# Windowed attention in blocks of 32 queries and 64 keys, with work moved between engines

## The diff under test

- A block k is now two windows of 32 queries (tokens 32(k % 2) and 32(k % 2) + 64 of a tile of 128), each with 64 keys; 16 heads x 2 windows make 128 rows by 8 slots. The mask is narrower, and the odd blocks lose their padding.
- Maxima and sums are taken of 512 numbers a partition instead of 768, the maxima in one instruction instead of two. Two slots are transposed at once: At and Pt occur once a block instead of twice.
- Scores and values become twice as many matmuls: scores 32 queries by 64 keys, values 64 keys by 32 queries.
- For every second unit of q and k, VectorE adds the two parts of the rotation itself (with a second product in place in PSUM); GpSimd adds the others.
- Both rsqrt chains move from VectorE to GpSimd, as 12 instructions each.
- T and At share one PSUM bank, psT; psA is gone, and psO has two banks.
- The output weights w_o are loaded apart from the other weights of the tail, earlier in the list.
- All five lists are new.

```diff
-    PAIRS, BLK = HEADS // 2, 64
-    KEYS = WIN + BLK
-    NBLK = N // BLK
+    PAIRS, QB, KEYS = HEADS // 2, 32, 64
+    NBLK = 2 * TILES
...
+def rsqrt_simple(eng, ch, y, x, half, tmp, first, op):
+    def two(out, in0, a, b, op0, op1):
+        ch.link(eng.tensor_scalar(out, in0, float(a), float(b), op0, op1))
+    def times(out, in0, in1):
+        ch.link(eng.tensor_tensor(out, in0, in1, ALU.mult))
+    two(half, x, first, 0.5, op, ALU.mult)
+    two(y.bitcast(I32), half.bitcast(I32), -0.5, GUESS, ALU.mult, ALU.add)
+    times(tmp, y, y)
...
+    times(y, half, y)
...
+    def load_out(sp, layer):
+        wait(sp, s["f"], (layer * NB - 1) * 10 + 1)
+        sp.dma_start(w_o[:, :, :], c.ins["w_o1"][layer]).then_inc(s["wo"], 16)
+
     def load_tail(sp, layer):
         wait(sp, s["out"], layer * NB)
-        sp.dma_start(w_o[:, :, :], c.ins["w_o1"][layer]).then_inc(s["wf"], 16)
...
-    psA = c.ps("w_psA")
-    psS = [c.ps(f"w_psS{j}") for j in range(2)]
-    psO = c.ps("w_psO")
+    psS = c.ps("w_psS", (128, 2, 512))
+    psO = c.ps("w_psO", (128, 2, 512))
...
                 elif kind == "S":
+                    for c4 in range(4):
+                        for h in range(2):
+                            rows = slice(64 * h, 64 * h + QB)
+                            pe.matmul(psS[QB * c4:QB * c4 + QB, h, 0:4 * KEYS], c.ident_bf[rows, rows],
+                                      c.band_bf[rows, min(k, 1), :], start=True, stop=False, skip_group_check=True)
                     for g in range(2):
-                        for h in range(2):
...
+                        for n in range(2):
+                            at = QB * (e + 2 * n)
+                            slot = KEYS * (2 * g + n)
+                            for c4 in range(4):
+                                for h in range(2):
+                                    rows = slice(64 * h, 64 * h + 64)
+                                    last = pe.matmul(psS[QB * c4:QB * c4 + QB, h, slot:slot + KEYS],
+                                                     qT[t % 2][rows, 4 * g + c4, at:at + QB],
+                                                     kT[rows, 4 * g + c4, 128 * t + at:128 * t + at + KEYS], start=False,
+                                                     stop=True, skip_group_check=True)
                 elif kind == "At":
+                    if psT_free:
+                        pe.wait_ge(*psT_free[-1])
+                    psT_free.append((s["pte"], r * NBLK + k + 1))
...
-                        last = pe.transpose(psA[0:rows, 128 * q:128 * (q + 1)], pb[k % 2][:, 4 * j + q, :], c.ident[:, :])
+                        last = pe.transpose(psT[:, 128 * q:128 * (q + 1)],
+                                            pb[k % 2][:, 2 * q:2 * q + 2, :].rearrange("p a b -> p (a b)"), c.ident[:, :])
                 elif kind == "Av":
...
-                    for q in range(4):
-                        for g in range(2):
-                            head = 2 * (4 * g + q) + j
-                            last = pe.matmul(psO[64 * g:64 * g + 64, BLK * (4 * j + q):BLK * (4 * j + q + 1)],
-                                             vals[0:rows, head * DH:(head + 1) * DH],
-                                             pT[0:rows, 4 * j + q, BLK * g:BLK * (g + 1)], start=True, stop=True)
+                    for h in range(2):
+                        for c4 in range(4):
+                            for g in range(2):
+                                for n in range(2):
+                                    rows, head = slice(64 * n, 64 * n + 64), 2 * (4 * g + c4) + h
+                                    last = pe.matmul(psO[64 * g:64 * g + 64, n, QB * (4 * h + c4):QB * (4 * h + c4 + 1)],
+                                                     vals[rows, head * DH:(head + 1) * DH],
+                                                     pT[k % 2][rows, 2 * h + g, QB * c4:QB * c4 + QB], start=True, stop=True,
+                                                     skip_group_check=True)
...
                 elif kind == "AB":
...
+                    if j % 2 == 0:
+                        wait(dve, s["ad"], r * UD + i // 2)
+                        dve.wait_ge(s["sq"], r * UR + i + 1)
+                        dve.tensor_tensor(halves_of[0], src, tab[0], ALU.mult)
+                        dve.tensor_tensor(halves_of[1], src[:, :, ::-1, :], tab[1], ALU.mult).then_inc(s["ab"], 1)
+                    else:
+                        ch = Chain(dve, s_rope, 2, r * UD + i // 2)
+                        dve.wait_ge(s["sq"], r * UR + i + 1)
+                        ch.link(dve.tensor_tensor(halves_of[1], src[:, :, ::-1, :], tab[1], ALU.mult))
+                        ch.link(dve.tensor_tensor(src, src, tab[0], ALU.mult))
+                        ch.end()
+                        dve.tensor_tensor(flat, psP[j % 2][:, :], turned, ALU.add).then_inc(s["ab"], 1)
...
+                elif kind == "Ra":
+                    nn = nrm[k]
+                    ch = Chain(pool, s_norm, 12, r * 2 + k)
+                    pool.wait_ge(s["rs"], r * UR + 8 * k + 8)
+                    rsqrt_simple(pool, ch, nn[:, 1, :], nn[:, 0, :], nn[:, 2, :], nn[:, 3, :], 1e-24, ALU.max)
+                    ch.end()
```

More of the change, by code:

```diff
@@ L74, in rsqrt @@
     fused(y, half, 5 * BETA ** 2, y, ALU.add)
+def rsqrt_simple(eng, ch, y, x, half, tmp, first, op):
[6 more added lines that the diff above has]
+    times(tmp, y, y)
+    times(tmp, tmp, half)
+    two(tmp, tmp, -2.0, STEP_A, ALU.mult, ALU.add)
+    times(y, tmp, y)
+    times(tmp, y, y)
+    times(tmp, tmp, half)
+    c1 = 2 * BETA * STEP_C ** 2
+    two(half, tmp, c1, -10 / 3 * BETA, ALU.mult, ALU.add)
+    times(half, half, tmp)
+    two(half, half, c1, 5 * BETA ** 2, ALU.mult, ALU.add)
+    times(y, half, y)
 def norm_tokens(c, dve, ch, out, src, stats, mv, rs, eps, consts=None):
@@ L157, in shape_constants @@
     out["causal"] = by_tile(np.tril(np.ones((N, N), np.float32)))
-    qpos, kpos = np.tile(np.arange(64), 2)[:, None], np.arange(-32, 64)[None, :]
+    qpos, kpos = np.tile(np.arange(32), 4)[:, None], np.arange(-32, 32)[None, :]
     band = (qpos - kpos >= 0) & (qpos - kpos <= 32)
-    out["band"] = np.stack([np.tile(np.where(m, 0.0, -1e30), (1, 4)) for m in (band & (kpos >= 0), band)],
+    inner = np.where(band, 0.0, -1e30)
+    outer = np.where(band & (kpos >= 0), 0.0, -1e30)
+    out["band"] = np.stack([np.concatenate([edge, inner, edge, inner], 1) for edge in (outer, inner)],
                            axis=1).astype(np.float32)
@@ L212, in setup @@
     c.ident_bf = c.sb("ident_bf", [D, D], BF16, keep=True)
-    c.band_bf = c.sb("band_bf", [D, 2, 384], BF16, keep=True)
+    c.band_bf = c.sb("band_bf", [D, 2, 256], BF16, keep=True)
     cT = c.sb("m_cT", [D, 2, NB])
@@ L1530, in windowed_layers @@
     v = [c.tables_1[:, 1024 * t:1024 * (t + 1)] for t in range(2)] + [c.sb(f"w_v{t}", [128, HEADS * DH]) for t in (2, 3)]
-    v_even = [c.X[0:KEYS, 1024 * j:1024 * (j + 1)] for j in range(2)]
+    v_even = [c.X[:, 1024 * j:1024 * (j + 1)] for j in range(2)]
     x_dram = nc.dram_tensor("x_stream", (D, T), F32).ap()
     x_back = w_hi[:, 0, 0:T].bitcast(F32)
-    pb = [c.sb(f"w_pb{j}", [128, PAIRS, KEYS + WIN * j]) for j in range(2)]
+    pb = [c.sb(f"w_pb{j}", [128, PAIRS, KEYS]) for j in range(2)]
     mx = c.sb("w_mx", [128, PAIRS])
     sm = [c.sb(f"w_sm{j}", [128, PAIRS]) for j in range(2)]
-    pT = c.sb("w_pT", [128, PAIRS, 128])
+    pT = [c.sb(f"w_pT{j}", [128, 4, 128]) for j in range(2)]
     oT = c.sb("w_oT", [128, PAIRS, N])
@@ L1555, in windowed_layers @@
     s_ve = [c.sem(f"w_s_ve{j}") for j in range(2)]
-    s_norm, s_sum, s_f = (c.sem("w_s_chain_" + k) for k in ("norm", "sum", "tail"))
+    s_norm, s_stats, s_root, s_sum, s_rope = (c.sem("w_s_chain_" + k) for k in ("norm", "stats", "root", "sum", "rope"))
+    UD = UR // 2
     def load_scl(sp, layer):
@@ L1574, in loads @@
         sp.dma_start(x_dram, c.X[:, :]).then_inc(s["xst"], 16)
+        load_out(sp, 0)
         load_tail(sp, 0)
@@ new lines, in windowed_layers @@
+            P3.3- wo0-- S2.0- At0.0- V3.0- wo1-- T2.0- V3.1- P0.0 T2.1- S3.0- T2.2- P0.1 At1.0- Av0.0-
+            T2.3- tr-- P0.2 T3.0- P0.3 S4.0- At2.0- V0.0 T3.1- Av1.0- T3.2- S5.0- T3.3- V0.1 P1.0 At3.0-
+            P1.1 Av2.0- S6.0- At4.0- P1.2 back-- Av3.0- At5.0- P1.3 g0-- S7.0- Av4.0- V1.0 a0-- At6.0-
+            V1.1 P2.0 g1-- Av5.0- T0.0 P2.1 a1-- At7.0- Av6.0- T0.1 P2.2 g2-- T0.2 Av7.0-""",
+        "act": """
+            Xe3.0-- Te2.3-- Xe3.1-- Sq0.2- Te3.0-- Sq0.3- Ot0.0-- Pt2.0-- Xe4.0-- Te3.1-- Xe4.1--
+            Te3.2-- Ve0.0- Te3.3-- Ot1.0-- Ve0.1- Sq1.0- Xe5.0-- Xe5.1-- Sq1.1- Pt3.0-- Ot2.0-- xh0.0
+            Pt4.0-- Xe6.0-- Sq1.2- xn--- Xe6.1-- Pt5.0-- Sq1.3- Ot3.0-- gg0--- Xe7.0-- Ve1.0- Xe7.1--
+            Pt6.0-- Ot4.0-- Ve1.1- gg1--- Sq2.0- Te0.0- Ot5.0-- Sq2.1- Pt7.0-- Te0.1- Ot6.0-- Sq2.2-
```

(97 more changed lines are left out.)

72 lines of the change are left out of this document (29 added, 43 removed).

## The computation

```python
def local_attention(q, k, v):
    w = WINDOW                       # 32
    ...
    def look(t):
        p = jnp.pad(t, ((0, 0), (0, 0), (1, 0), (0, 0), (0, 0)))
        return jnp.concatenate([p[:, :, :nw], p[:, :, 1:]], axis=3)
    bk2, bv2 = (look(bk), look(bv))
    ...
    mask = (it < jb) | (it > jb + w) | (jb == -1)
    sim = jnp.einsum('bhwie,bhwje->bhwij', bq, bk2) * QK_SCALE
    sim = jnp.where(mask, -jnp.finfo(sim.dtype).max, sim)
    attn = jax.nn.softmax(sim, -1)
    out = jnp.einsum('bhwij,bhwje->bhwie', attn, bv2)
...
for i in range(DEPTH):               # 6
    x = attn_layer(shift_tokens(x), Wqkv[i], q_scale[i], k_scale[i], Wo[i]) + x
    x = ffn_layer(shift_tokens(x), ln_g[i], ln_b[i], W1[i], b1[i], W2[i], b2[i]) + x
```

## Baseline

| | |
|---|---|
| time, median of 3 runs | 2547.62 us (2533.65 to 2552.36) |
| the profiled execution's own time | 2536.73 us |
| its span | 2535.0 us |
| busy over the span | PE 92%, VectorE 79%, ScalarE 73%, GpSimd 50% |
| granted TensorE clock from 1040 to 2480 us | 0.99 to 1.00 of full |
| transposes of q and k from 1500 to 2100 us | 552, at 64 a round: 8.6 rounds, 69.6 us each |

### Its profile

How to read it: one execution, slowest core, us unless ns; L and a number is a source line. 1 busy time by engine, 2 the same in 40 slices (tenths; PEclk the granted TensorE clock), 3 DMA queues, 4 the chain that set the end, 5 groups by cost and what they waited for, 6 DMA issues and landing times.

```text
span 2535.0 us, 60549 instructions
## 1 busy us (share of the span) xinstructions
PE 2325.2 (92%) x22196; PEld 1663.6 (66%) x22196; DVE 2004.9 (79%) x4390; ACT 1850.2 (73%) x4176; POOL 1277.4 (50%) x1093
## 2 busy tenths in 40 slices
PE   6798689999966899999999999999999999999996
PEld 3476368888754666666666666666667666666762
DVE  2599477777777888888888898888888888888862
ACT  2255478888744788877888888887788788878772
POOL 0132010000005877776777777776777677766650
PEclk8899799999987999999999999999999999999997
DMA  2000112221002111012111111102111111111110
GB/s 86 9 2 1 44 69 75 75 75 67 27 22 77 35 30 38 25 39 56 41 39 33 52 41 27 39 25 56 41 39 39 50 35 33 27 51 44 25 29 21
DMA packets 37812, 103.90 MB, mean 41 GB/s; under 512 B 7953, under 2 KB 13393, under 8 KB 34705
## 3 DMA queue, kind: packets, MB, share of 16 engines
q1 hardware_dynamic: 37520, 100.04, 13.8%
HBM read 50.61 MB, written 2.23 MB: 21 GB/s over the span
## 4 chain that ended last, share of the span: by engine, by line
PE 40%; DVE 16%; ACT 4%; issue 3%; DMA 3%; POOL 3%; SPq 1%; DVEq 0%; ACTq 0%; POOLq 0%
PE w_psP L1766 12%; PE w_psO L1816 6%; PE w_psF L1713 4%; PE w_psA L1799 4%; PE w_psF L1734 4%; PE w_psT L1773 3%; PE w_psS L1789 3%; DVE w_rs L67 2%; DVE w_bb L1915 2%; DVE w_ab L1914 2%; DVE w_sm L1937 2%; PE w_psF L1738 2%; PE w_psS L1783 1%; DVE w_mx L1931 1%; DVE w_nrm L1921 1%
## 5 line engine op out<-in xcount | busy, mean ns | idle before, releaser
L2006 POOL TENSOR_TENSOR w_ab<-w_ab,w_bb 128x512 f32<-128x512 f32 x384 | 491.9, 1284 | 210.5 <-DVE w_bb L1915 210.4
L2011 POOL TENSOR_TENSOR w_ab<-w_ab,w_nrm 128x512 f32<-128x512 f32 x384 | 397.7, 1052 | 125.1 <-DVE w_nrm L67 125.1
L1866 ACT ACTIVATE w_pb<-w_psS,w_mx 128x96 f32<-128x96 f32 x1536 | 391.2, 360 | 3.3 <-DVE w_mx L1931 2.6
L1842 ACT ACTIVATE w_sq<-w_psP 128x512 f32<-128x512 f32 x384 | 232.0, 604 | 157.5 <-PE w_psP L1766 152.1
L2016 POOL TENSOR_TENSOR w_pb<-w_pb,w_sm 128x768 f32<-128x768 f32 x192 | 282.4, 1471 | 111.6 <-DVE w_sm L1938 111.6
L1766 PE MATMUL w_psP<-w_hi,w_xh 128*128 128x512 f32 x576 | 300.6, 522 | 24.8 <-DVE w_bb L1915 12.2
L1914 DVE TENSOR_TENSOR w_ab<-w_psP,w_tabs 128x512 f32<-128x512 f32 x384 | 263.1, 685 | 63.9 <-ACT w_sq L1842 56.9
L1931 DVE TENSOR_REDUCE w_mx<-w_psS 128x4 f32<-128x384 f32 x384 | 201.7, 547 | 115.5 <-PE w_psS L1789 115.5
L1873 ACT ACTIVATE w_pT<-w_psA 128x512 f32<-128x512 f32 (+1 forms) x384 | 233.0, 607 | 64.0 <-PE w_psA L1799 63.2
L1921 DVE TENSOR_REDUCE w_nrm<-w_sq 128x8 f32<-128x512 f32 x384 | 258.7, 674 | 5.9 <-ACT w_sq L1842 3.8
L1915 DVE TENSOR_TENSOR w_bb<-w_psP,w_tabs 128x512 f32<-128x512 f32 x384 | 261.3, 681 | 0.0
(11 more groups left out here) (300 smaller groups left out, 5094.8 us busy)
## 6 DMA issues: line engine op xcount, KB each, us to landing
e_gb<-gate_rows SPq DMA_DIRECT2D x16, 1024.0 KB, 4.7
X<-tables_layer SPq DMA_DIRECT2D x48, 256.0 KB, 3.5
X<-w_v SPq DMA_DIRECT2D x48, 256.0 KB, 3.1
e_raw<-in_w_moe SPq DMA_DIRECT2D x32, 256.0 KB, 5.2
w_raw<-in_w_qkv SPq DMA_DIRECT2D x20, 384.0 KB, 3.7
X<-tables_layer SPq DMA_DIRECT2D x48, 128.0 KB, 3.1
w_o<-in_w_o SPq DMA_DIRECT2D x6, 512.0 KB, 4.6
w_xs<-H SPq DMA_DIRECT2D x24, 128.0 KB, 2.2
```

Of the source, the lines that this page charges most:

```text
L1866: last = act.activation(pb[k % 2][:, 4 * j + q, WIN * (k % 2):], psS[j][:, q * KEYS:(q + 1) * KEYS], ACT.Exp, bias=mx[:, 4 * j + q:4 * j + ...
L2006: pool.tensor_tensor(a, a, bb[:, i % 2, :], ALU.add).then_inc(s["ad"], 1)
L2011: pool.tensor_tensor(a, a, nrm[k // 2][:, 1, 8 * (i % 8):8 * (i % 8) + 8].unsqueeze(2).to_broadcast([128, 8, DH]), ALU.mult).then_inc(s["n ...
```

## Expected

TensorE was taken to set the pace; 3.5 us from transposes plus 1 us of slack made 4.5 us a round, 108 us over 24 rounds, from 2547.6 to about 2440, put at 2450 us for new couplings, range 2360 to 2550.

## Measured

The kernel now needs 5.0% less time.

The kernel after the change took 2423.18 us (median of 4 runs, 2411.03 to 2427.11) against 2549.99 us before: a ratio of 0.9504 with a 95% interval of 0.9448 to 0.9561, some 127 us less. The profiled execution has a span of 2425.3 us against 2535.0, so the pair of traces shows 110 us of the difference.

What follows compares the result with a forecast made beforehand.

Steps and rivals of the forecast that it cites:

- every microsecond saved per round is 24 us: Last six layers: TensorE, busy 116.78 of 120 us, sets the pace, so savings per round count over 24 rounds.
- The slack that the other engines leave TensorE: Less work on VectorE and ScalarE leaves TensorE more slack, worth perhaps 1 us a round.
- One set of transposes less a block: TensorE's probability transposes: one set of four per 64-query block instead of two, 0.44 us each, 3.5 us a round.
- Mask and scores with values: TensorE per block: 0.85 to 1.55 us plus 0.65 to 1.3 for values, together about today's 2.2 us.
- the 10 to 21 assumed: TensorE's shorter score and value records, 64 each a block, were estimated at between 10 and 21 ns a record.
- the case in which values stay at 39 ns: Value records 39 ns, scores 21: block 3.8 us instead of 2.2, about 2770 us; slower by over 1% given 0.14.
- VectorE lost: VectorE per round: some 13 us removed (maxima, sums, rsqrt chains), about 6.4 us added by eight additions and their waits.
- The new maxima: VectorE's maxima per block, now 0.93 us, were taken to become half-size.

## Afterwards

### Why the prediction was right in the number and wrong in a step

The prediction gave 2450 us, in a range of 2360 to 2550; measured were 2423 us, a gain of 127 us where 98 were forecast. Direction, range and most prices held, but the reason was only half the reason.

**The main cause.** The gain has two halves: the relief of the engines that TensorE waits for, which pays by itself, and TensorE's shorter work, which pays only once that relief is there. Both were tried with stand-ins on the kernel before, its lists and waits unchanged. An estimated 84 us less work on TensorE alone (half of the probability transposes left out) gave 6.5 us (ratio 0.9979, interval 0.9956 to 1.0002). Less work on VectorE, ScalarE and GpSimd alone gave 62.8 us (0.9759). Both together gave 118.4 us (2423.47 us, 0.9544), as much as the change within its interval. Of the relief, the chains of small steps that compute reciprocal roots on VectorE (rsqrt), stopped after two of nine steps, gave 34.1 us by themselves, less on ScalarE and GpSimd 37.7, and narrower maxima and sums on VectorE nothing. The change does both in its own way: TensorE is busy 106.9 us less in the stage, and its waits for other engines and transfers sum to 18 us instead of 54; the 23.8 us of waits for the normalized tokens, the largest of them, are gone. The chains are on GpSimd, evictions of transposed probabilities are 192 instead of 384, and a scaling of probabilities on GpSimd takes 1043 ns instead of 1471. That these made the waits go in the kernel after is inferred from the stand-ins; no run took one of them out of it cleanly.

**The step that failed.** The prediction read from TensorE's 116.78 of 120 us that it set the pace, "so every microsecond saved per round is 24 us". A busy engine can still be held up by another's chain. In the kernel before, 16% of the span lay on VectorE in the chain of waits that ended last, and 23.8 us of TensorE's waits ended with the normalized tokens behind a rsqrt chain. With TensorE's work cut alone, its idle time in the stage rose from 56.4 to 86.8 us, and an estimated 36 us more went to a lower granted clock, nearly always right after such a wait. So the saving of 84 us was not 84 us. In the kernel after the chain stands on GpSimd, at some 0.2 us a step (128x4), and VectorE's share of the chain that ended last is 2%.

**The term that was mis-sized.** The slack that the other engines leave TensorE was put at 1 us a round, 24 us. The bundle of relief that was tried gave 62.8 us, some 2.6 us a round. It is larger than the change's on VectorE (1165.6 us busy in the stage against 1236.6), so it is rather too much for the change's share. In the change itself TensorE's waits for others fell by 36 us, 1.5 a round.

**The prices that held.** One set of transposes less a block: forecast 0.44 us, measured 0.47, since the set that is left takes 0.41. Mask and scores with values: 1.02 + 1.07 = 2.09 us a block against 2.2, forecast as about equal. The records cost 12.3 ns (scores) and 16.7 ns (values), within the 10 to 21 assumed, so the case in which values stay at 39 ns (2770 us) did not come. With the transposes 0.47 us a block shorter, the values 0.17 shorter, and mask and scores 0.07 longer, TensorE's own saving is (0.47 + 0.17 - 0.07) x 8 x 24 = 109 us by these starts, and 106.9 by busy time; forecast were 3.5 us a round, 84 us. VectorE lost 185 / 24 = 7.7 us a round, forecast 6.6. The new maxima are not half the size, as the prediction has it, but two thirds (512 numbers instead of 768).

**What was luck.** That the forecast came so near is in part chance. TensorE's work fell by some 23 us more than forecast, relief of the others took away 36 us of its waits instead of 24, and 31 us of gaps inside its series of matmuls, which the forecast did not have, took most of that back.

**After the change** TensorE does set the pace: with its probability transposes done twice, an estimated 84 us of added work cost some 47 us (ratio 0.9689 against 0.9504), while its idle time fell from 53 to 29 us and its clock, short of full for some 7 us before, stayed at full.

**Open.** What the additions on VectorE, the new lists and the shared bank are worth was not isolated. The two runs that put the moves or the blocks back into the new lists took 2857 and 2712 us, because their units were set into lists made for others, and settle nothing. The early load of the output weights is probably worth little: TensorE waited for the old one 6.8 us in the stage. How the 37.7 us from ScalarE and GpSimd come about is not shown beyond the 12 us less of waits for the normalized tokens.

### What to carry to other kernels

An engine that is 97% busy need not be the one whose work pays: look at who stands in the chain of waits beside it, and test by taking work from one engine at a time with every wait left in place. If a cut pays nothing alone and pays once another engine is relieved, two limits lie close to each other, and a change has to lower both. On one and the same engine some work weighs and other work does not: here shorter chains that the busy engine waits for gave 34 us, and 89 us less of maxima and sums gave nothing.

### What the runs showed of the hardware

**Tiny VectorE steps in lockstep with GpSimd.** Steps of 128x4 took about 1 us beside a running GpSimd instruction (0.97 us, and 2.20 us for two) and 0.16 us without one, and nine of them 5.6 us (1749.7 to 1755.3 us). On GpSimd, in the kernel after, a step is short (count, total us and mean ns behind the bar):

```profile
L84 POOL TENSOR_TENSOR w_rs<-w_rs 128x4 f32<-128x4 f32 x63 | 12.6, 199 | 5.1
```

The Trainium skill says on the page SBUF — State Buffer, section "Who interferes with whom", that a VectorE instruction with two SBUF inputs contends with a GpSimd instruction that reads SBUF, and that contention for the port pair the two share is an exclusive lock. The trace agrees: the four slow steps end within 0.1 us of GpSimd's instructions, which end at 1751.2, 1752.2, 1753.4 and 1754.4 us.

**Gaps inside long series of matmuls.** The kernel after has 84380 instructions against 60549, and TensorE stands still within a series of matmuls of one wait. Timeline of PE in the kernel after:

```profile
1707.42 1.11 PE L1850 MATMUL w_psO<-w_pT,X 64*64 64x32 f32 x59
1710.16 0.31 PE L1850 MATMUL w_psO<-w_pT,X 64*64 64x32 f32 x5 [1.63 <-issue]
```

its busy time by stretch there:

```profile
1704.00:1708.00 4.00, 4.00 (x145) 2.87 (x138) 3.87 (x8) 3.98 (x10) 2.28 (x3) 1.00 0.07 21
1708.00:1712.00 4.00, 2.37 (x45) 1.71 (x38) 2.31 (x4) 3.80 (x9) 3.17 (x11) 0.94 0.08 24
1712.00:1716.00 4.00, 4.00 (x13) 2.69 (x11) 1.55 (x3) 2.91 (x9) 2.95 (x5) 0.64 0.28 81
```

and the instruction queue in the whole run (packets, MB, share of 16 engines):

```profile
q8 instruction: 274, 4.49, 0.8%
```

Such gaps sum to 31 us in the stage (15.1 + 13.6, and 2.1 at other lines), 41 in all; the kernel before has none of them on its matmuls, with 180 packets on that queue. A packet of that queue moves between 1707.4 and 1708.2 us, just before this gap. So it is with nearly all of them: 39 of the 41 gaps end 2.1 to 3.0 us after such a packet starts to move. TensorE waits there for its next instructions, as far as the trace tells; no run took this away alone. After the 1.63 us gap the granted clock goes from 1.00 to 0.94 and 0.64: part of that stretch at 1.2 GHz. The Trainium skill says on the page Runtime: NRT & Kernel Launch, section "Instruction fetch mechanics", that instructions come in blocks of 16 KiB and that the cost of going from one to the next is mostly hidden; 4.49 MB in 274 packets fit the size, and by the 41 gaps (244 packets start to move in the stage) it is mostly hidden here too, but not always.
